# A decoder layer on eight cores: the order of four pieces of work and the cut of the last output

## Chip, cores and metric

The kernel runs on the 8 cores of one Trainium2 chip, one row of the batch to a core; the cores exchange nothing. The time is the device time of the slowest core, in microseconds (us). Each core has a TensorE (matmuls, "PE" in the profile; its weight loads are "PEld"), a VectorE ("DVE"), a ScalarE ("ACT"), a GpSimd ("POOL") and a SyncE ("SP"), which here issues the loads and stores.

## What is computed

One pre-norm decoder layer in f32 on 512 tokens of width 512 per core. Cut to what matters:

```python
x = x + self_attn(ln(x))    # 16 heads of 32, 8 kv heads, rope, causal softmax, @ wo
x = x + cross_attn(ln(x))   # latent queries q_c = q @ W_dq (192 wide), 64 context tokens,
                            # scores = nope part + rope part (q_c @ W_qr), band mask, @ W_o
x = x + ffn(ln(x))

def weight_quant(w):        # ternary weights
    scale = clip(mean(abs(w)), EPS)
    return clip(round(w / scale), -1, 1) * scale

def h_bitlinear(x, w):      # act_quant: 8 bits, one scale per token; fwht: Hadamard rotation
    return act_quant(fwht(x)) @ weight_quant(w).T

def ffn(x):                 # gate and up: 512 -> 2048, down: 2048 -> 512
    return h_bitlinear(silu(h_bitlinear(x, w_gate)) * h_bitlinear(x, w_up), w_down)
```

## The kernel before

The tokens lie in four tiles of 128 (`t` = 0 to 3), the width in four chunks of 128. Each engine has its own instruction list, written out by hand in program order; an engine takes its list strictly in order, and engines wait for one another on semaphores (`wait_ge(sems[name], count)`), which the helpers raise when an instruction is done. So what an engine does next is set by the order of calls in its block, and when it does it by the waits in those calls. `step` and `settle` are VectorE's waits for its own results. The eight banks of PSUM are handed on by `take(bank)`: TensorE waits there until the bank's last reader is through.

**Weights of the feed-forward part.** Gate, up and down weights (n = 0, 1, 2) pass in this order through one buffer `wst` in quarters of 1024 KB, loaded by SyncE in `load_ffn(n)`. A quarter of up is loaded when the same quarter of gate has been read for the last time (semaphore `gated`), a quarter of down when up's has (`ternary`). Gate and down become ternary by two passes per quarter: VectorE's `scaled(n, quarter)` (L1217, multiply and add a rounding constant, in place) and ScalarE's `rounded_signs(n, quarter)` (L920), which waits for the semaphore `scaled`. Up is done by ScalarE's `signs_and_sums(1, quarter)` (L895 and L901) and then VectorE's `ternary(1, quarter)` (L1211). ScalarE's `magnitudes(2, quarter)` sums the down weights as they come.

**Self-attention.** TensorE computes scores in 32 pieces j; ScalarE takes the exponentials (`pt`, L944), one per j, and in between does other work at fixed j: `rounded_signs(0, 0)` to `(0, 2)` behind j of `SIGNS_AT`, and `(0, 3)` behind the last exponential and a cast (`wqr_hi`, L1079). GpSimd and VectorE each add up half of the probabilities of a group of four pieces (`psum`; VectorE in `sum_probabilities(n)`, n = 0 to 6, L1261 and L1264), from which TensorE's `denominators` (L551) takes its input; the third denominators, of c = 2, wait for sum 5. VectorE's loop calls `normalise_heads(c)` (L1287, L1289) ahead of every second sum and `scaled(0, n - 3)` behind sums 4 to 6. Behind the last denominators ScalarE does `signs_and_sums(1, 0)` to `(1, 2)`, with a cast of the second half of the rotary query weights (`wqr1`, loaded by SyncE as `in_wqr1` behind the third quarter of up) between them, and then `evacuate_xt(4 + t)` (L883): it copies the transposes of the second layer norm out of PSUM, which TensorE's `latent_queries` reads.

**Cross-attention.** VectorE goes through `rotate_queries`, `ternary`, `mask_and_centre`, `denominators` and `cross_low` in a written order; TensorE goes through `rope_queries` (L591), scores, transposes and `cross_out`.

**Feed-forward.** TensorE loops over n = 4 t + g, 16 groups, and two turns more: `ffn_gate_up(t, (g,))` (L689), then `ffn_hidden_rotate` (L701) of the group two before, and with it the integers, transposes and rotations of other tiles. VectorE follows with `scaled_gate` (L1379), `hidden` (L1390, written to `hid`), `pair` (L1399, L1400), `high_half` (L1411, L1412), `sums_across` and `differences_across` (L1419, L1423), the per-token scales (`ffn_maximum2`, L1429, and `ffn_scales2`) and the integers of the last tile (L1449, L1453). GpSimd does part of the Hadamard butterflies (L1734, L1735). `ffn_down_transposes(t)` (L713) and `ffn_down(t)` (L726), 16 matmuls over 512 columns into one bank, make the output of tile t; VectorE's `ffn_out(t)` (L1465) scales it, adds the residual and raises `y`, for which SyncE's store of the tile waits.

## Time and profile before

| | |
|---|---|
| three runs | 331.63, 331.5, 329.52 us; median 331.5 |
| the profiled execution | 330.97 us; span of its slowest core (core 3) 329.0, cores 326.1 to 329.0 |
| TensorE | 306.7 us busy (93%), weight loads 227.1 (69%) |
| VectorE | 248.0 us (75%) |
| ScalarE | 165.4 us (50%) |
| GpSimd | 127.0 us (39%) |
| mean granted TensorE clock | 0.880 to 0.893 of full speed over the cores |

The span runs from the first to the last instruction of a core; the profiled execution's own time is 2.0 us longer. Busy times are sums over the whole span and mix stages in which different engines set the pace. The granted clock is the share of 2.4 GHz that TensorE was given; it is 1.00, 0.81 or 0.50 in most stretches.

### The profile page before, as it was taken

The numbers are of one execution on the slowest core, as the hardware profiler recorded it, in microseconds if no ns is written. First come the engines' busy times: TensorE is split into PE (matmuls) and PEld (weight loads), VectorE is DVE, ScalarE is ACT, GpSimd is POOL, SyncE is SP. The second block draws the span as 40 slices with busy tenths as digits, with TensorE's granted clock in tenths as the row PEclk, the third lists the DMA queues.
The fourth block names the chain that finished last, engine by engine and source line by source line (L and its number), as shares of the span: only waits on it lengthen the run. The fifth ranks groups of instructions, "written<-read, shape, count | busy, mean of one in ns | idle before, by whom it ended". The sixth has DMA issues, their size and how long they took to land.

```text
span 329.0 us, 5136 instructions; the slowest of 8 cores (326.1 to 329.0 us)
## 1 busy us (share of the span) xinstructions
PE 306.7 (93%) x2028; PEld 227.1 (69%) x2028; DVE 248.0 (75%) x345; ACT 165.4 (50%) x207; POOL 127.0 (39%) x107
## 2 busy tenths in 40 slices
PE   5999999999999999799999979998999999797875
PEld 5888988885433333134499979987879999795642
DVE  2588678878844989845546999897977679997993
ACT  1441211212489758688546550453466734657461
POOL 2368200001037838201615894405100666593500
PEclk9698888888888888578888997999999999999799
DMA  6987999999953016547000163030000000000002
GB/s 180 297 287 117 193 210 132 136 336 310 345 177 101 0 67 180 203 128 253 2 2 2 47 209 129 0 129 0 0 3 2 2 1 2 2 2 0 34 0 96
DMA packets 14023, 35.49 MB, mean 108 GB/s; under 512 B 1744, under 2 KB 2384, under 8 KB 12720
## 3 DMA queue, kind: packets, MB, share of 16 engines
q1 hardware_dynamic: 13344, 34.05, 38.4%
q0 software_dynamic: 656, 1.11, 1.3%
q8 instruction: 16, 0.26, 0.3%
q14 instruction: 7, 0.06, 0.1%
HBM read 29.07 MB, written 1.05 MB: 92 GB/s over the span
## 4 chain that ended last, share of the span: by engine, by line
PE 72%; DVE 16%; issue 5%; ACT 3%; DMA 1%; POOL 0%; SPq 0%; DVEq 0%; ACTq 0%
PE ps L689 7%; PE ps L503 5%; PE ps L560 5%; PE ps L521 5%; PE ps L534 5%; PE ps L591 4%; PE ps L701 4%; PE ps L474 3%; PE ps L584 3%; PE ps L586 3%; PE ps L585 3%; PE ps L576 3%; PE ps L493 3%; PE ps L448 2%; PE ps L406 2%
## 5 line engine op out<-in xcount | busy, mean ns | idle before, releaser
L1243 DVE TENSOR_REDUCE negmax<-ps 128x2 f32<-128x1024 f32 x32 | 38.5, 1222 | 8.5 <-PE ps L503 8.5
L944 ACT ACTIVATE pt<-ps 128x1024 f32<-128x1024 f32 x32 | 31.2, 1023 | 11.1 <-PE ps L521 11.0
L521 PEld LDWEIGHTS ps<-qs,ks 98*128 98x128 f32 x64 | 12.7, 227 | 20.6 <-ACT pt L944 14.3
L503 PE MATMUL ps<-ks,qs 96*128 96x512 f32 x64 | 26.6, 501 | 0.0
L521 PE MATMUL ps<-qs,ks 98*128 98x512 f32 x64 | 23.3, 485 | 1.7 <-ACT pt L944 0.9
L1675 POOL TENSOR_TENSOR psum<-pt,pt 128x1024 f32<-128x1024 f32 x4 | 10.1, 2534 | 28.6 <-ACT pt L944 14.6
L701 PE MATMUL ps<-had_sb,hid 128*128 128x128 f32 x128 | 18.7, 292 | 2.5 <-DVE hid L1390 2.5
L534 PE MATMUL ps<-pt,vw 128*32 128x512 f32 x128 | 20.8, 729 | 0.0
L991 ACT ACTIVATE sgate<-sg 128x512 f32<-128x512 f32 x16 | 10.1, 629 | 20.3 <-DVE sg L1379 20.2
L1287 DVE RECIPROCAL rcp<-ps 128x512 f32<-128x512 f32 x4 | 13.4, 3356 | 8.3 <-issue 5.4
L1681 POOL DMA_DIRECT2D qs<-rows x4 | 2.4, 594 | 44.8 <-ACT rows L935 44.8
L1697 POOL TENSOR_TENSOR vp_lo<-vp,vp_hi 128x512 fp32r<-128x512 f32 x8 | 17.1, 2176 | 4.4 <-ACT vp_hi L1096 4.4
L1734 POOL TENSOR_TENSOR hy<-hx 128x512 f32<-128x512 f32 x7 | 8.9, 1271 | 25.2 <-DVE hx L1400 25.2
L689 PE MATMUL ps<-fqT,up_w 128*128 128x128 bf16 x256 | 16.9, 219 | 1.8 <-DVE hid L1390 1.8
L701 PEld LDWEIGHTS ps<-had_sb,hid 128*128 128x128 f32 x128 | 16.4, 200 | 2.9 <-DVE hx L1400 2.6
L689 PE MATMUL ps<-fqT,gate_w 128*128 128x128 bf16 x256 | 16.9, 219 | 0.8 <-ACT fqT L982 0.8
L1615 POOL TENSOR_SCALAR vare<-mv 128x1 f32<-128x1 f32 x12 | 3.7, 312 | 35.5 <-DVE mv L1169 35.5
L560 PE MATMUL ps<-wo_sb,aT 128*128 128x512 f32 x32 | 17.1, 703 | 0.0
L689 PEld LDWEIGHTS ps<-fqT,gate_w 128*128 128x128 fp8e4 x256 | 15.2, 98 | 2.1 <-ACT fqT L982 1.0
L1714 POOL TENSOR_TENSOR ex<-ex,xrec 128x1024 f32<-128x1024 f32 x4 | 9.5, 2393 | 18.1 <-DVE xrec L1341 18.1
L689 PEld LDWEIGHTS ps<-fqT,up_w 128*128 128x128 fp8e4 x256 | 14.9, 98 | 2.1 <-DVE hid L1390 2.1
L726 PE MATMUL ps<-down_w,f2qT 128*128 128x512 fp8e4 x64 | 14.5, 379 | 1.3 <-ACT f2qT L1021 1.1
(201 smaller groups left out, 842.7 us busy)
## 6 DMA issues: line engine op xcount, KB each, us to landing
wox_sb<-in_wox SPq DMA_DIRECT2D x8, 512.0 KB, 12.5
wst<-in_gateT SPq DMA_DIRECT2D x4, 1024.0 KB, 11.5
wst<-in_upT SPq DMA_DIRECT2D x4, 1024.0 KB, 6.3
wst<-in_downT SPq DMA_DIRECT2D x4, 1024.0 KB, 6.2
qs<-parts SPq DMA_DIRECT2D x24, 128.0 KB, 10.7
wuqT_sb<-in_wuqT SPq DMA_DIRECT2D x2, 768.0 KB, 11.3
ks<-parts SPq DMA_DIRECT2D x12, 128.0 KB, 8.7
xcur<-in_x SPq DMA_DIRECT2D x4, 256.0 KB, 4.9
```

Of the source, the lines that this page charges most:

```text
L503: mm = pe.matmul(ps[:, b0 + u, :], qs[0:96, h + u, t * P:(t + 1) * P], ks[0:96, h // 2, :], start=True, stop=True)
L521: mm = pe.matmul(ps[:, b0 + u, :], ks[0:98, pair, kt * P:(kt + 1) * P], qs[0:98, 2 * pair + u, :], start=True, stop=True)
L534: mm = pe.matmul(ps[HD * strip:HD * (strip + 1), b, :], vw[:, kt, g * HD:(g + 1) * HD], pt[(8 * c + 2 * kt + strip // 2) % 8][:, 512 * (st ...
L560: mm = pe.matmul(ps[:, t + 2, :], aT[:, c, t * P:(t + 1) * P], wo_sb[:, c, :], start=c == 0, stop=c == KC - 1)
L591: mm = pe.matmul(to, a, b, start=n == 0, stop=stop and n == len(pairs) - 1)
L689: mm = pe.matmul(ps[:, b, u * P:(u + 1) * P], w[:, c, f:f + P], fqT[:, t % 2, c, :], start=c == 0, stop=c == KC - 1)
L701: mm = pe.matmul(ps[:, b, u * P:(u + 1) * P], hid[t % 2][:, 4 * g + u, :], had_sb[:, 0, 0:P].bitcast(F32), start=True, stop=True)
L726: mm = pe.matmul(ps[:, DOWN_BANK[t], :], f2qT[:, k, :], down_w[:, k, :], start=k == 0, stop=k == FC - 1)
L944: act.activation(pt[j % 8][:, :], ps[:, b0:b0 + 2, :].rearrange("p b q -> p (b q)"), ACT.Exp, scale=SELF_SCALE).then_inc(sems["probs"], 1)
L1243: dve.tensor_reduce(negmax[:, t, h:h + 2], ps[:, b0:b0 + 2, :], AX.X, ALU.max, negate=True).then_inc(sems["smax"], 1)
L1287: step(dve.reciprocal(rcp[:, :], ps[:, b + 1, :]))
L1697: pool.tensor_tensor(to, whole, hi.bitcast(F32), ALU.subtract).then_inc(sems[name + "_lo"], 1)
```

## The change

Four edits, all in the order of work, and one in the size of the last instructions.

1. End of self-attention: VectorE's scalings of gate quarters 1, 2 and 3 stood behind sums 4, 5 and 6. Scaling 1 now stands behind sum 5, scalings 2 and 3 behind the last `normalise_heads`. ScalarE's `rounded_signs(0, 1)` moves from behind j = 26 to behind j = 28, and rounding 2 from behind j = 29 to behind the last exponential and the cast, ahead of rounding 3.
2. Cross-attention: VectorE's `ternary(1, 2)` moves from ahead of `rotate_queries(1)` to behind `denominators(0)`.
3. Feed-forward: `ffn_down(0)` moves from behind the third group of the last tile (g = 2) to behind the loop's turn n = 16, that is behind the last gate and up products and the hidden rotation of group 14. VectorE's `ffn_out(0)` and `pair(3, 1)` move behind the maximum and scales of tile 2.
4. The last output (t = 3) is made in two halves of 256 columns, the second in a bank of its own, with two passes of VectorE and two stores.

```diff
--- before.py
+++ after.py
@@ -55,7 +55,7 @@
 
 OUTPUTS_AT = [2, 6, 10, 14]
 SUMS_AT = [3, 7, 11]
-SIGNS_AT = [23, 26, 29]
+SIGNS_AT = [23, 28]
 
 
 MAXIMA_AT = 2
@@ -75,6 +75,7 @@
 HIDDEN_BANK = [5, 6, 5, 6]
 DOWN_T_BANK = [[0, 7], [1, 3], [2, 4], [5, 6]]
 DOWN_BANK = [0, 7, 0, 7]
+LAST_BANK = 1
 
 SEMAPHORES = """
 x_in0 x_in1 x_in2 x_in3 in_ident in_ctx in_wk in_wq in_wv in_rope in_wuk in_wuqT0 in_wuqT1 in_wuv in_wox0 in_wox1 in_wox2 in_wox3
@@ -257,6 +258,10 @@
                 return "f2intT", 2 * t + half + 1 if t < NT - 1 else 2 * t + 1
             return "f2intT_tail", 1
 
+        def output_parts(t):
+
+            return (slice(0, D // 2), slice(D // 2, D)) if t == NT - 1 else (slice(0, D),)
+
         def wait_for(engine, name, count):
             engine.wait_ge(sems[name], count)
 
@@ -363,9 +368,10 @@
             load("in_rope_x", (ropex_sb[:, :, :], rope_cross))
             load_ffn(2)
             for t in range(NT):
-                sp.wait_ge(sems["y"], t + 1)
-                sp.dma_start(out[t * P:(t + 1) * P, :], xcur[:, t, :]).then_inc(sems["store"], 16)
-            sp.wait_ge(sems["store"], 16 * NT)
+                for part, cols in enumerate(output_parts(t)):
+                    sp.wait_ge(sems["y"], t + part + 1)
+                    sp.dma_start(out[t * P:(t + 1) * P, cols], xcur[:, t, cols]).then_inc(sems["store"], 16)
+            sp.wait_ge(sems["store"], 16 * (NT + 1))
 
         @block.tensor
         def _(pe):
@@ -718,14 +724,18 @@
             def ffn_down(t):
                 if t == 0:
                     pe.wait_ge(sems["downed"], 4)
-                take(DOWN_BANK[t])
-                for half in range(2):
-                    wait_for(pe, *transposed_ready(t, half))
-                    for c in range(8):
-                        k = 8 * half + c
-                        mm = pe.matmul(ps[:, DOWN_BANK[t], :], f2qT[:, k, :], down_w[:, k, :], start=k == 0, stop=k == FC - 1)
-                mm.then_inc(sems["down_ps"], 1)
-                reader[DOWN_BANK[t]] = ("y", t + 1)
+                for part, cols in enumerate(output_parts(t)):
+                    b = LAST_BANK if part else DOWN_BANK[t]
+                    take(b)
+                    for half in range(2):
+                        if cols.start == 0:
+                            wait_for(pe, *transposed_ready(t, half))
+                        for c in range(8):
+                            k = 8 * half + c
+                            mm = pe.matmul(ps[:, b, cols], f2qT[:, k, :], down_w[:, k, cols], start=k == 0,
+                                           stop=k == FC - 1)
+                    mm.then_inc(sems["down_ps"], 1)
+                    reader[b] = ("y", t + part + 1)
 
 
 
@@ -861,7 +871,7 @@
                     ffn_rotate(t + 2)
                 if t == NT - 1 and g == 0:
                     ffn_down_transposes(0, (0, 1))
-                if t == NT - 1 and g == 2:
+                if n == FG * NT:
                     ffn_down(0)
             ffn_down_transposes(1, (0, 1))
             ffn_down(1)
@@ -1071,7 +1081,8 @@
             act.wait_ge(sems["st_ps"], 2 * H)
             act.wait_ge(sems["in_wqr0"], 16)
             act.copy(wqr_hi[0][:, :], wqr0[:, :]).then_inc(sems["wqr_hi"], 1)
-            rounded_signs(0, 3)
+            for quarter in (2, 3):
+                rounded_signs(0, quarter)
             act.wait_ge(sems["pv"], 4 * KC)
             act.wait_ge(sems["den"], KC)
             signs_and_sums(1, 0)
@@ -1461,9 +1472,11 @@
                                 ).then_inc(sems["f2intT_tail"], 1)
 
             def ffn_out(t):
-                dve.wait_ge(sems["down_ps"], t + 1)
-                dve.scalar_tensor_tensor(xcur[:, t, :], ps[:, DOWN_BANK[t], :], f2s[:, t, 5:6], xcur[:, t, :],
-                                         ALU.mult, ALU.add).then_inc(sems["y"], 1)
+                for part, cols in enumerate(output_parts(t)):
+                    dve.wait_ge(sems["down_ps"], t + part + 1)
+                    b = LAST_BANK if part else DOWN_BANK[t]
+                    dve.scalar_tensor_tensor(xcur[:, t, cols], ps[:, b, cols], f2s[:, t, 5:6], xcur[:, t, cols],
+                                             ALU.mult, ALU.add).then_inc(sems["y"], 1)
 
             for t in range(NT):
                 dve.wait_ge(sems[f"x_in{t}"], 16)
@@ -1503,9 +1516,11 @@
                 sum_probabilities(n)
                 if n < 4:
                     copy_outputs(4 + n)
-                else:
-                    scaled(0, n - 3)
+                elif n == 5:
+                    scaled(0, 1)
             normalise_heads(KC - 1)
+            scaled(0, 2)
+            scaled(0, 3)
             for t in range(NT):
                 dve.wait_ge(sems["wo_ps"], t + 1)
                 dve.tensor_tensor(xcur[:, t, :], ps[:, t + 2, :], xcur[:, t, :], ALU.add).then_inc(sems["x1"], 1)
@@ -1521,9 +1536,9 @@
             for quarter in range(2):
                 ternary(1, quarter)
             mask_and_centre(0)
-            ternary(1, 2)
             rotate_queries(1)
             denominators(0)
+            ternary(1, 2)
             mask_and_centre(1)
             denominators(1)
             ternary(1, 3)
@@ -1583,10 +1598,10 @@
                     pair(t, 0)
             hidden(NT - 1, FG - 1)
             ffn_maximum2(2, 0)
-            ffn_out(0)
-            pair(NT - 1, 1)
             ffn_maximum2(2, 1)
             ffn_scales2(2)
+            pair(NT - 1, 1)
+            ffn_out(0)
             high_half(NT - 1)
             sums_across(NT - 1)
             differences_across(NT - 1)
```

## Rows read from the trace of the kernel before

**Rows 1.** The page, part 4: shares of the chain that ended last, by engine.

```profile
PE 72%; DVE 16%; issue 5%; ACT 3%; DMA 1%; POOL 0%; SPq 0%; DVEq 0%; ACTq 0%
```

**Rows 2.** Timeline 104 to 136: start, us, engine, line, operation, [idle before <-releaser].

```profile
114.15 2.80 DVE L1261 TENSOR_TENSOR psum<-psum,pt 128x1024 f32<-128x1024 f32 x1
...
127.55 3.17 POOL L1666 TENSOR_TENSOR psum<-psum,pt 128x1024 f32<-128x1024 f32 x1
...
128.43 3.38 DVE L1217 TENSOR_SCALAR wst<-wst,wthr 128x2048 f32<-128x2048 f32 x1
...
134.19 1.28 DVE L1217 TENSOR_SCALAR wst<-wst,wthr 128x2048 f32<-128x2048 f32 x1
...
134.42 1.93 PE L551 MATMUL ps<-psum,ones 128*32 128x512 f32 x8 [2.25 <-DVE psum L1264]
```

**Rows 3.** Timeline 136 to 186, end of self-attention and start of cross-attention.

```profile
144.03 2.01 ACT L920 ACTIVATE gate_w<-wst,unmagic 128x2048 fp8e4<-128x2048 f32 x1
...
147.26 1.91 ACT L895 ACTIVATE up_w<-wst 128x2048 fp8e4<-128x2048 f32 x1 [1.22 <-issue]
...
150.66 0.69 DVE L1289 TENSOR_TENSOR aT<-ps,rcp 128x512 f32<-128x512 f32 x1
...
152.00 1.05 ACT L1079 CAST wqr_hi<-wqr 128x1024 fp32r<-128x1024 f32 x1 [0.79 <-DMA wqr<-in_wqr]
...
164.73 0.59 ACT L883 COPY xT<-ps 128x512 f32<-128x512 f32 x1 [4.00 <-PE ps L389]
```

**Rows 4.** DMA issues 144 to 165: KB each, median us from issue to landing.

```profile
wst<-in_upT SPq DMA_DIRECT2D x1, 1024.0 KB, 8.2
wqr<-in_wqr SPq DMA_DIRECT2D x1, 512.0 KB, 4.7
```

**Rows 5.** Windows: busy us of PE, PEld, DVE, ACT, POOL, then clock, DMA share, GB/s.

```profile
134.00:136.00 2.00, 1.58 (x8) 0.23 (x8) 1.47 (x2) 0.76 (x1) 0.00 (x0) 0.51 0.39 98
...
166.00:168.00 2.00, 2.00 (x18) 2.00 (x17) 0.84 (x2) 0.39 (x1) 0.92 (x2) 0.81 0.00 0
199.00:201.00 2.00, 2.00 (x11) 2.00 (x10) 2.00 (x7) 0.00 (x0) 0.00 (x0) 0.50 0.79 275
```

**Rows 6.** Timeline 186 to 216 of VectorE and TensorE, in cross-attention.

```profile
193.19 3.39 DVE L1211 SCALAR_TENSOR_TENSOR up_w<-wst,wthr,up_w 128x2048 fp8e4<-128x2048 f32 x1
...
196.50 0.41 DVE L1300 TENSOR_TENSOR xc<-ps,ropex_sb 128x256 f32<-128x256 f32 x1
...
197.29 0.39 PE L591 MATMUL ps<-qc,wqr_hi 128*128 128x256 f32 x1 [1.81 <-DVE xs L1301]
...
209.43 2.26 DVE L1211 SCALAR_TENSOR_TENSOR up_w<-wst,wthr,up_w 128x2048 fp8e4<-128x2048 f32 x1
```

**Rows 7.** Timeline 290 to 332, the last tile of the feed-forward part.

```profile
297.42 1.27 POOL L1735 TENSOR_TENSOR hx<-hy 128x512 f32<-128x512 f32 x1
...
299.26 0.69 DVE L1379 TENSOR_TENSOR sg<-ps,gsc 128x512 f32<-128x512 f32 x1 [2.35 <-PE ps L689]
...
300.47 1.22 DVE L1419 TENSOR_TENSOR hy<-hx 128x1024 f32<-128x1024 f32 x1
...
303.93 0.68 DVE L1390 TENSOR_TENSOR hid<-sgate,ps 128x512 f32<-128x512 f32 x1
...
304.76 2.05 PE L701 MATMUL ps<-had_sb,hid 128*128 128x128 f32 x8 [2.46 <-DVE hid L1390]
...
306.92 0.69 DVE L1399 TENSOR_TENSOR hx<-hx,ps 128x512 f32<-128x512 f32 x1 [0.51 <-PE ps L701]
...
320.62 1.29 PE L713 MATMUL ps<-ident_b,f2q 128*128 128x128 bf16 x16 [1.12 <-DVE f2q L1453]
...
322.11 3.61 PE L726 MATMUL ps<-down_w,f2qT 128*128 128x512 fp8e4 x16 [0.19 <-DVE f2qT L1460]
...
325.76 0.75 DVE L1465 SCALAR_TENSOR_TENSOR xcur<-ps,f2s,xcur 128x512 f32<-128x512 f32 x1 [3.14 <-PE ps L726]
```

**Rows 8.** DMA issues of the whole span: the stores of the output.

```profile
out<-xcur SPq DMA_DIRECT2D x4, 256.0 KB, 2.0
```


## The prediction

> **What bounds the kernel now.** I read the page first: the chain that ended last is 72% TensorE and 16% VectorE [rows 1], so an edit pays only where another engine makes TensorE wait, or lies on the chain itself. Then I read the chain and the timeline in the four places that the diff touches.
> At the end of self-attention TensorE waits 2.25 us for VectorE's second probability sum before it starts the third denominators at 134.42; ahead of that sum VectorE spends 3.38 us on a scaling of the gate's weights [rows 2]. After the last denominators TensorE runs the output projection, and ScalarE works through the up weights from 147.26 to 160.73, then sits idle 4.00 us until the first transposes of the second layer norm reach it at 164.73 [rows 3]. In cross-attention VectorE is busy without a gap, and TensorE waits 1.81 us for it, behind a ternary pass of 3.39 us [rows 6]. At the end the last gate product comes after the first down product, VectorE waits 2.35 us for it, TensorE later waits 2.46 us for the last hidden tile, and after a last wait of 0.51 us, at 306.92, the chain is VectorE alone up to the last transposes [rows 7].
>
> **The part at the end of attention: what leaves VectorE.** Scaling 1 moves from ahead of sum 5 to behind it, scalings 2 and 3 behind the last normalisation. The tempting figure is the whole 3.38 us. The rows say less: GpSimd's sum lasts from 127.55 to 130.72, and VectorE's scaling, begun at 128.43, ends 1.1 us after it; alone the same scaling takes 1.28. A VectorE sum of the same kind, at 114.15 and likewise beside GpSimd, took 2.80 [rows 2]. The sum that now starts at 128.43 inherits the wait: it ends about 131.8. The two sums take 2.6 us now, from the scaling's end at 131.81 to 134.42, so the second ends 1.3 later, and the denominators start near 133.1: 1.3 us won. The Trainium skill ("GPSIMD Engine Reference", section "1. Specifications") has the two engines share SBUF interfaces where a VectorE instruction has two SBUF inputs or runs in a two-port mode. By that rule the inherited wait is as sure as the old one; without it the sum would take its undisturbed time, and 3.3 us would be won.
> Against this stands ScalarE: its second rounding (2.0 us a piece, [rows 3]) now lies between the last but three and the last but two exponential, where TensorE waits for the latter, while two roundings later in this stretch are gone. Walking exponentials and products through in order gives 0.5 us where TensorE's clock had stood, and 2.1 where it had fallen and now stands. I take 1.3 us won, bounds -0.5 (a new fall of the clock) and 2.1.
>
> **The same part: what is queued behind it.** Call T the moment the last denominators let ScalarE go, 147.26 now. Roundings 2 and 3 wait for scalings that stand behind the last reciprocal and product, which end at 151.35, T + 4.1 [rows 3]. So rounding 2 starts at T + 4.1 + 1.28 = T + 5.4, and the two end at T + 9.3. ScalarE, done with its exponentials and one cast, has nothing else: the queue is in order, and behind the roundings stand the up weights, which took 13.47 us with a wait of 0.79 in them, so 12.7 of work. It gets through at T + 22.0 and only then evacuates the transposes; before it did so at T + 17.5. That is 4.5 us late after all 4.00 us of slack are used up.
> SyncE's queue moves too: the third up quarter waits for rounding 2, and behind it stands the second half of the rotary query weights, which ScalarE wants between its up quarters. Now both are issued about T + 7.4. ScalarE asks for it at T + 13.3. At 4.7 us from issue, as now, it lands without a wait; behind a transfer that needs 8.2 us when shared it lands at T + 15.6 [rows 4]. I take 1.2 us, bounds 0 and 2.3. The loads of the last up quarter and of the rotary table shift with it, and are wanted more than 10 us later.
> Sum: 4.5 + 1.2 - 1.3 = 4.4 us later for the first latent queries, bounds 2.4 and 7.3. From there TensorE is the chain for 15 us, so it is paid in full.
> The clock comes on top. TensorE would stand idle some 5 us ahead of the latent queries. After its wait of 2.25 us the granted clock was 0.51 from 134, and after the wait of 1.81 it was 0.50 from 199; around 166 it is 0.81 [rows 5]. So a fall to the lower level (1.2 GHz) is likely. Four us at 0.50 instead of 0.81 cost 4 x (1 - 0.50/0.81) = 1.5 us; six cost 2.3. I take 1.6, bounds 0 and 2.4. This part: **+6.0 us**.
>
> **The ternary pass.** Pass 2 moves behind the second half of the rotary queries and the first denominators. It runs at 3.39 us where it is now and pass 3 at 2.26 [rows 6]; the difference is GpSimd, which is through with its low parts by the new place. VectorE's work is otherwise the same and stays gapless, so I take 1.0 us won. TensorE loses its wait of 1.81 us, but gets others later (transposes that wait for GpSimd's normalisation). The down weights' third quarter is loaded only when pass 2 is done, some 6 us later than now; its magnitudes stand on ScalarE ahead of an evacuation that the low parts need. In place of the 8.2 us of a load that others shared [rows 4] I take it to be alone and to fit. Bounds: 1.5 won, and 1.2 lost where it does not fit or the clock falls.
>
> **The down product behind the last gate products.** The first down product takes as long as the last, 3.61 us [rows 7]. Without it ahead, the last gate product is there before VectorE has finished the token's scales at about 296.9 (the wait of 2.35 ends at 299.26), so scaling and hidden tile 14 follow at once. The next bound is GpSimd's butterfly, which ends at 298.69; from there the order is sums, differences, pair, last hidden tile, 3.46 us in the present trace (the tile starts at 303.93). So the tile starts about 302.2: 1.7 us won. TensorE fills the time with the moved product, 299.2 to 302.8, so the hidden rotation that took 2.05 us at the low clock, after 2.46 us of idleness, starts at once. VectorE's order (maximum, scales, pair, then the output) loses 0.4 of the 0.51 it now waits for that rotation. The last integers come **2.1 us** earlier: all between is VectorE's own. Bounds: 2.3 and, if the butterfly is late, 0.3.
> What is late next: TensorE finishes the third down product earlier and then waits about 1.9 us for the last integers instead of 1.12 [rows 7]. A wait of that length let the clock fall in cross-attention. I take +0.4, bounds 0 and 1.4.
>
> **The last output in halves.** Two runs of 16 matmuls of 256 columns instead of one of 512: the columns are the same, 3.61 us, plus some 0.2 for twice the instructions (estimate). The last output pass shrinks from 0.75 us over 512 columns [rows 7] to about 0.45; one over 256 took 0.41 [rows 6]. The store lands 2.0 us after its issue for 256 KB [rows 8]; half the bytes can win 0 to 0.4. The first half's pass and store hide under the second product. I take **-0.4**, bounds -0.7 and +0.2. The new bank was released long before.
>
> **The sum.** 6.0 - 1.0 - 2.1 + 0.4 - 0.4 = +2.9 us. The profiled execution took 330.97 us with a span of 329.0, so 333.9; the median of the runs shown is 331.5, half a microsecond above it. Forecast: **334.0 us**. One per cent, 3.3 us, is about what a measurement of this kernel can tell from no change.
>
> **The rivals.**
> *The clock pays it back (faster).* A long pause on all eight cores could end the state in which TensorE is granted 0.81. If the latent queries then ran at 1.00, the 15 us of TensorE work would lose up to 15 x 0.19 = 2.8 us, of which about 1.9 lie on the chain where VectorE doesn't hold it. With no wait for the rotary weights and 2.1 us won ahead, the first part is 4.5 - 2.1 - 1.9 = +0.5; with -1.2, -2.3 and -0.5 for the rest, 327.5. It decides in the stretch after 165. Against it: the clock came back from 0.50 to 0.81, not to 1.00, after the wait at 134. Chance 0.13. The Trainium skill ("TensorE: Matmul & The Clock Gate", section "Seeing it yourself") ties a third rate of 13/16 to the matmul load of several cores of a die and lets it hold while that load lasts. By that rule a pause would end it; the trace shows the rate, and no pause of such length beside it.
> *ScalarE late and the clock low (slower by over 1%).* Rotary weights 2.1 us late, 2.4 us for the clock, the late down weights in place of the gain in cross-attention (+0.3), 1.3 for the clock under the last product: 4.5 + 2.1 - 1.0 + 2.4 + 0.3 - 2.1 + 1.3 - 0.4 = +7.1, 338.1. Any two of these suffice for more than one per cent. Chance 0.27.
> *The moved product brings nothing.* If VectorE, not the gate product, holds the last tile, 0.3 us is won in place of 2.1, and the time is 335.8. For it: VectorE is 0.3 us or less from being gapless in this stretch. Against: the waits of 2.35 and 2.46 us. Chance 0.1.
>
> **How the numbers follow.** The forecast as such, 331 to 336.5, has 0.5, and is spread over both sides of one per cent. Faster by over 1% comes from the first rival, most of it: 0.1. Slower by over 1%: the second, most of the third, and a third of the forecast's own: 0.43. The rest, 0.47, is no change. For eight times in ten the range goes to 329.0 below and 338.5 above.
>
> **What the changed profile would show.** ScalarE idle for about 8 us between the cast and rounding 2, no idleness ahead of the evacuation, and TensorE idle some 5 us ahead of the latent queries, then a low granted clock: the first part. A wait of about 1 us, not 2.25, ahead of the third denominators. Pass 2 at about 2.3 us. No wait of TensorE ahead of the last hidden rotation, and VectorE's wait of 0.51 gone. Two last outputs of about 0.45 us. The forecast is wrong if ScalarE's roundings turn out not to wait for the last normalisation, if the pause leaves the clock high, or if the wait for the rotary weights is long.

## The result, and the profile after

The changed kernel takes **334.8 us** (median of 6 runs, 333.8 to 336.8) against 330.6 us (6 runs, 329.5 to 331.6): a ratio of **1.0127, 95% interval 1.0087 to 1.0167**. That is slower by 1.3%, 0.8 us above the forecast. The profiled execution took 335.0 us; its slowest core, core 1, has a span of 332.9 us, where that of before had 329.0.

The chain that ended last is less TensorE's (72% before, [rows 1]), and more ScalarE's (3% before) and DMA's (1% before):

```profile
PE 66%; DVE 18%; ACT 6%; DMA 4%; issue 3%; POOL 3%; SPq 0%; DVEq 0%; ACTq 0%
```

The end of self-attention, from the timeline of core 1 (start, us, engine, line, operation, [idle before <- releaser]); it answers to [rows 2, 3]:

```profile
128.23 3.16 POOL L1681 TENSOR_TENSOR psum<-psum,pt 128x1024 f32<-128x1024 f32 x1
...
129.28 3.19 DVE L1272 TENSOR_TENSOR psum<-psum,pt 128x1024 f32<-128x1024 f32 x1
...
132.58 1.23 DVE L1275 TENSOR_TENSOR psum<-psum,pt 128x1024 f32<-128x1024 f32 x1
...
133.95 1.26 PE L557 MATMUL ps<-psum,ones 128*32 128x512 f32 x8 [1.12 <-DVE psum L1275]
...
136.91 1.99 ACT L930 ACTIVATE gate_w<-wst,unmagic 128x2048 fp8e4<-128x2048 f32 x1
...
139.87 0.83 PE L527 MATMUL ps<-qs,ks 98*128 98x512 f32 x2 [1.46 <-ACT pt L954]
...
141.66 1.04 ACT L1083 CAST wqr_hi<-wqr 128x1024 fp32r<-128x1024 f32 x1
...
151.48 2.47 DVE L1228 TENSOR_SCALAR wst<-wst,wthr 128x2048 f32<-128x2048 f32 x2
152.79 3.90 ACT L930 ACTIVATE gate_w<-wst,unmagic 128x2048 fp8e4<-128x2048 f32 x2 [10.09 <-DVE wst L1228]
...
163.14 1.05 ACT L1090 CAST wqr_hi<-wqr 128x1024 fp32r<-128x1024 f32 x1 [2.62 <-DMA wqr<-in_wqr]
...
171.77 1.05 ACT L893 COPY xT<-ps 128x512 f32<-128x512 f32 x2
172.48 6.62 PE L582 MATMUL ps<-xT,wdq_sb 128*128 128x128 f32 x32 [6.51 <-ACT xT L893]
```

Read it downwards. The third denominators wait 1.12 us instead of 2.25, but the rounding at 136.91 then makes TensorE wait 1.46 us for the next exponential. ScalarE idles 10.09 us until the two scalings are there, then 2.62 us for the rotary weights, and reaches the transposes at 171.77 without any idle time in front of them, where it had 4.00 us to spare. TensorE idles 6.51 us ahead of the first latent queries.

TensorE's clock around it, from windows of core 1 (busy us of PE, PEld, DVE, ACT, POOL, then granted clock, DMA share, GB/s); it answers to [rows 5]:

```profile
134.00:136.00 2.00, 2.00 (x11) 0.89 (x12) 1.68 (x2) 0.01 (x1) 0.28 (x1) 0.81 0.43 180
140.00:142.00 2.00, 2.00 (x10) 0.61 (x14) 0.54 (x1) 1.99 (x3) 0.00 (x0) 0.58 0.42 139
172.50:174.50 2.00, 2.00 (x9) 2.00 (x10) 0.00 (x0) 0.33 (x1) 0.00 (x0) 0.50 0.03 8
178.50:180.50 2.00, 1.91 (x17) 1.70 (x16) 0.73 (x2) 1.30 (x3) 0.00 (x0) 0.96 0.00 0
```

There are two falls. The first, on its way down to 0.50 (1.2 GHz) in the window at 140, stands behind the wait of 1.46 us. It came on cores 0, 1, 2, 4 and 5, which took 13.25 to 13.37 us from the third denominators to the output projection; on cores 3, 6 and 7 the clock stayed at 0.81, and they took 12.06. The second, behind the long pause, came on all eight cores. Core 1 is at 0.50 until 178 us and then soon at 1.00. How the clock comes back is seen better on core 4, whose pause was shorter (4.33 us); the last two windows are of core 3 of before, which has no such pause:

```profile
174.00:176.00 2.00, 2.00 (x16) 1.83 (x15) 0.52 (x2) 1.52 (x4) 0.00 (x0) 0.81 0.00 0
180.00:182.00 2.00, 2.00 (x20) 2.00 (x19) 1.69 (x6) 1.71 (x2) 1.74 (x1) 0.96 0.00 0
...
180.00:182.00 2.00, 2.00 (x13) 1.83 (x12) 1.05 (x4) 1.31 (x4) 0.13 (x1) 0.81 0.00 0
182.00:184.00 2.00, 2.00 (x19) 1.95 (x17) 1.93 (x3) 2.00 (x5) 2.00 (x2) 0.97 0.00 0
```

It comes back to 0.81, and goes to 1.00 at about 180 us, as it does in before: on every core of both profiles it reaches 1.00 between 179 and 183 us. So the pause did not end the state of 0.81.

The moved ternary pass and the last tile, from the timeline of core 1; they answer to [rows 6, 7]:

```profile
208.10 2.26 DVE L1222 SCALAR_TENSOR_TENSOR up_w<-wst,wthr,up_w 128x2048 fp8e4<-128x2048 f32 x1
...
304.01 1.28 POOL L1750 TENSOR_TENSOR hx<-hy 128x512 f32<-128x512 f32 x1
...
305.31 1.23 DVE L1430 TENSOR_TENSOR hy<-hx 128x1024 f32<-128x1024 f32 x1 [0.62 <-POOL hx L1750]
...
308.79 0.68 DVE L1401 TENSOR_TENSOR hid<-sgate,ps 128x512 f32<-128x512 f32 x1
...
311.14 1.05 PE L707 MATMUL ps<-had_sb,hid 128*128 128x128 f32 x8
...
325.06 1.29 PE L719 MATMUL ps<-ident_b,f2q 128*128 128x128 bf16 x16 [0.58 <-DVE f2q L1464]
...
326.54 3.71 PE L735 MATMUL ps<-down_w,f2qT 128*128 128x256 fp8e4 x32 [0.19 <-DVE f2qT L1471]
...
330.29 0.48 DVE L1478 SCALAR_TENSOR_TENSOR xcur<-ps,f2s,xcur 128x256 f32<-128x256 f32 x1 [1.26 <-PE ps L735]
```

GpSimd's butterfly at 304.01 stands 6.59 us behind that of before (297.42), VectorE's sums 4.84 (300.47), the last transposes 4.44 (320.62): the last tile gives back 2.15 us between these cores.

**Stages.** Cores differ by some us ahead of the place where the change begins, so I cut each core's timeline at eight starts and take the median of each stage over the 8 cores of the profiled execution: second to third denominators (den 2-3); from there to the output projection (proj); to the first latent queries (latent); to up's first ternary pass (pass 0); from the first mask, which follows pass 0 after 6.16 us everywhere, to the first scaled gate group (cross); to the last transposes (ffn); to the end of the last output (out); to the end of the span (store).

| kernel | den 2-3 | proj | latent | pass 0 | cross | ffn | out | store |
|---|---|---|---|---|---|---|---|---|
| before | 14.47 | 11.55 | 18.52 | 16.75 | 58.76 | 72.94 | 5.88 | 2.47 |
| after | 13.34 | 13.25 | 25.30 | 17.44 | 57.70 | 71.12 | 5.70 | 2.14 |
| difference | -1.13 | +1.70 | +6.78 | +0.69 | -1.06 | -1.82 | -0.18 | -0.33 |

The sum of the differences is +4.65 us; the median span of the cores went from 327.05 to 331.45.

Two things must be known for the experiments. They ran on other chips, where TensorE was granted 1.00 in most of the stretch in which it had 0.81 here, so stages and times compare only among themselves. And some executions show single cores or a die at a lower mean clock and are slower by it, so the ratios below leave these executions out, the times are medians of all, and the column "cores" is the median span of all cores whose mean clock was above 0.94 in all runs of the kernel, beside the same of before on that chip.

### The profile page after: what moved, and what is told of

Read it like the earlier page. It is cut to its first block, busy times and chain, and to the rows that moved or that the text cites. A ratio compares the mean times of both kernels' runs of the same rounds, so it can differ in the third digit from the quotient of the medians.

```text
span 332.9 us, 5170 instructions; the slowest of 8 cores (328.0 to 332.9 us)
## 1 busy us (share of the span) xinstructions
PE 304.6 (92%) x2044; PEld 224.9 (68%) x2044; DVE 249.0 (75%) x346; ACT 165.1 (50%) x207; POOL 125.3 (38%) x107
## 3 DMA queue, kind: packets, MB, share of 16 engines
HBM read 29.07 MB, written 1.05 MB: 90 GB/s over the span
## 4 chain that ended last, share of the span: by engine, by line
PE 66%; DVE 18%; ACT 6%; DMA 4%; issue 3%; POOL 3%; SPq 0%; DVEq 0%; ACTq 0%
PE ps L695 7%; PE ps L509 5%; PE ps L527 4%; PE ps L540 4%; PE ps L590 4%; PE ps L592 3%; PE ps L591 3%; PE ps L597 3%; PE ps L582 3%; PE ps L480 3%; PE ps L707 3%; PE ps L499 3%; PE ps L454 2%; DMA wqr<-in_wqr 2%; PE ps L412 2%
## 5 line engine op out<-in xcount | busy, mean ns | idle before, releaser
L527 PEld LDWEIGHTS ps<-qs,ks 98*128 98x128 f32 x64 | 12.6, 226 | 21.8 <-ACT pt L954 15.3
L540 PE MATMUL ps<-pt,vw 128*32 128x512 f32 x128 | 21.6, 754 | 0.0
L1690 POOL TENSOR_TENSOR psum<-pt,pt 128x1024 f32<-128x1024 f32 x4 | 10.1, 2527 | 29.1 <-ACT pt L954 14.7
L1298 DVE RECIPROCAL rcp<-ps 128x512 f32<-128x512 f32 x4 | 13.4, 3356 | 10.1 <-PE ps L557 9.7
L1001 ACT ACTIVATE sgate<-sg 128x512 f32<-128x512 f32 x16 | 10.1, 628 | 19.4 <-DVE sg L1390 19.3
L707 PE MATMUL ps<-had_sb,hid 128*128 128x128 f32 x128 | 17.8, 282 | 1.1 <-ACT hx L1008 1.1
L1729 POOL TENSOR_TENSOR ex<-ex,xrec 128x1024 f32<-128x1024 f32 x4 | 11.5, 2881 | 17.6 <-DVE xrec L1352 17.6
L695 PEld LDWEIGHTS ps<-fqT,up_w 128*128 128x128 fp8e4 x256 | 14.8, 98 | 3.5 <-DVE hid L1401 3.5
L707 PEld LDWEIGHTS ps<-had_sb,hid 128*128 128x128 f32 x128 | 15.6, 192 | 1.5 <-ACT hx L1008 1.3
L582 PE MATMUL ps<-xT,wdq_sb 128*128 128x128 f32 x64 | 10.4, 338 | 6.5 <-ACT xT L893 6.5
L1712 POOL TENSOR_TENSOR vp_lo<-vp,vp_hi 128x512 fp32r<-128x512 f32 x8 | 15.1, 1920 | 3.2 <-ACT vp_hi L1107 3.2
L735 PE MATMUL ps<-down_w,f2qT 128*128 128x512 fp8e4 (+1 forms) x80 | 14.6, 336 | 1.7 <-ACT f2qT L1031 1.5
## 6 DMA issues: line engine op xcount, KB each, us to landing
wst<-in_gateT SPq DMA_DIRECT2D x4, 1024.0 KB, 12.1
```

What stands on the lines that cost most here:

```text
L527: mm = pe.matmul(ps[:, b0 + u, :], ks[0:98, pair, kt * P:(kt + 1) * P], qs[0:98, 2 * pair + u, :], start=True, stop=True)
L540: mm = pe.matmul(ps[HD * strip:HD * (strip + 1), b, :], vw[:, kt, g * HD:(g + 1) * HD], pt[(8 * c + 2 * kt + strip // 2) % 8][:, 512 * (st ...
L582: mm = pe.matmul(ps[:, 6 + m, i * P:(i + 1) * P], wdq_sb[:, c, m * P:(m + 1) * P], xT[:, c, t * P:(t + 1) * P], start=c == 0, stop=c == KC ...
L695: mm = pe.matmul(ps[:, b, u * P:(u + 1) * P], w[:, c, f:f + P], fqT[:, t % 2, c, :], start=c == 0, stop=c == KC - 1)
L707: mm = pe.matmul(ps[:, b, u * P:(u + 1) * P], hid[t % 2][:, 4 * g + u, :], had_sb[:, 0, 0:P].bitcast(F32), start=True, stop=True)
L735: mm = pe.matmul(ps[:, b, cols], f2qT[:, k, :], down_w[:, k, cols], start=k == 0, stop=k == FC - 1)
```

## The experiments

| kernel | time, before (us) | ratio, interval | cores, before (us) |
|---|---|---|---|
| attention part alone | 333.6, 316.7 | 1.0445, 1.035 to 1.054 | 322.8, 310.1 |
| change without it | 316.3, 316.7 | 0.9976, 0.991 to 1.004 | 307.1, 310.1 |
| early scalings | 326.2, 316.7 | none given | 308.2, 310.1 |
| rotary weights first | 325.5, 316.7 | 1.020, 1.010 to 1.030 | 316.5, 310.1 |
| ternary pass alone | 316.6, 317.0 | 0.9975, 0.991 to 1.004 | 309.6, 310.1 |
| down product alone | 318.8, 317.0 | none given | 307.9, 310.1 |
| halves alone | 317.1, 317.0 | 1.0057, 1.002 to 1.010 | 309.9, 310.1 |
| early scalings and rotary weights first | 314.1, 317.0 | none given | 307.4, 310.1 |
| the same, rounding in the gap | 314.5, 319.2 | **0.9864, 0.977 to 0.996** | 306.1, 311.0 |
| matmuls in the pause | 323.2, 319.2 | 1.024, 1.016 to 1.032 | 317.2, 311.0 |
| changed kernel again | 327.2, 316.7 | 1.042, 1.029 to 1.055 | 319.0, 309.4 |

Their stages, as above:

| kernel | den 2-3 | proj | latent | pass 0 | cross | ffn | out | store |
|---|---|---|---|---|---|---|---|---|
| attention part alone | 13.12 | 12.10 | 23.30 | 17.11 | 58.73 | 72.65 | 5.89 | 2.44 |
| change without it | 14.26 | 11.47 | 15.34 | 14.71 | 57.73 | 71.13 | 5.71 | 2.18 |
| early scalings | 13.11 | 12.15 | 15.67 | 14.76 | 57.73 | 71.12 | 5.71 | 2.13 |
| rotary weights first | 13.13 | 12.16 | 22.47 | 17.16 | 57.74 | 71.12 | 5.71 | 2.15 |
| ternary pass alone | 14.25 | 10.56 | 15.34 | 14.69 | 57.73 | 73.26 | 5.88 | 2.47 |
| down product alone | 14.24 | 11.38 | 15.34 | 14.71 | 58.81 | 71.13 | 5.88 | 2.47 |
| halves alone | 14.25 | 10.71 | 15.34 | 14.70 | 58.78 | 72.65 | 5.71 | 2.14 |
| early scalings, weights first | 13.11 | 12.10 | 15.34 | 14.70 | 57.74 | 71.13 | 5.70 | 2.14 |
| the same, rounding in the gap | 13.12 | 10.88 | 15.34 | 14.71 | 57.73 | 71.13 | 5.70 | 2.16 |
| matmuls in the pause | 13.11 | 12.10 | 24.30 | 15.48 | 57.72 | 71.12 | 5.71 | 2.13 |
| changed kernel again | 13.12 | 12.09 | 24.62 | 17.16 | 57.72 | 71.13 | 5.71 | 2.14 |

### The attention part alone

```diff
-SIGNS_AT = [23, 26, 29]
+SIGNS_AT = [23, 28]
...
-                else:
-                    scaled(0, n - 3)
+                elif n == 5:
+                    scaled(0, 1)
             normalise_heads(KC - 1)
+            scaled(0, 2)
+            scaled(0, 3)
```

together with the roundings behind the cast, as in the change; the rest as before.

> The kernel before with the attention part of the change alone (first rounding behind exponential 23, second behind 28, third and fourth behind the cast; scalings 2 and 3 behind the last normalisation). Theory (ScalarE late): the whole loss is this part. In the changed kernel, medians over the cores put the first latent queries 7.5 us and the first mask 7.9 us later than before, so this kernel takes 330.6 + 7.9 = about 338.5 us, ScalarE idles 8 to 10 us between the cast and the third rounding, and TensorE idles 5 to 7 us ahead of the latent queries. Rival (the parts lean on each other: the moved ternary pass delays cross-attention or the moved product eats a gain): this part costs less than 5 us alone, 335 or less. Rival (the clock pays it back): the time between the first latent queries and the first mask shrinks by 2 us or more, and the loss stays below 5.5 us.

Its time rises by 4.5%, and the whole loss is in it: 322.8 against 310.1 us for a core, where the whole change has 319.0 against 309.4. ScalarE's rows in core 4, its slowest (timeline):

```profile
144.77 3.89 ACT L920 ACTIVATE gate_w<-wst,unmagic 128x2048 fp8e4<-128x2048 f32 x2 [7.87 <-DVE wst L1218]
...
155.73 1.04 ACT L1080 CAST wqr_hi<-wqr 128x1024 fp32r<-128x1024 f32 x1 [3.23 <-DMA wqr<-in_wqr]
...
164.36 1.05 ACT L883 COPY xT<-ps 128x512 f32<-128x512 f32 x2
```

The wait is 7.9 us, and the rival of a cost below 5 us falls. The rival that the clock pays it back can't be tested where the clock is 1.00 anyway; on the first chip the stage "pass 0" decides against it, with 17.44 us after and 16.75 before. The absolute time that I expected, 338.5, was for cores at 0.81 and doesn't apply; the loss, 12.7 us a core, is larger than the 7.9 that I expected from there, which led to the last experiment.

### The change without it

> The changed kernel with the attention part undone: the moved ternary pass, the moved down product and the halves remain. Theory: these three win 1.1 + 1.9 + 0.5 us as medians over the cores say, so about 327.1 us, against 330.6 before and 334.8 for the whole change. Its two parts and the first experiment add up to the whole change within 1 us. Rival (the last stretch won only because the tile came late, with GpSimd and the down weights further ahead than before): 329 us or more.

```diff
-SIGNS_AT = [23, 28]
+SIGNS_AT = [23, 26, 29]
...
-            for quarter in (2, 3):
-                rounded_signs(0, quarter)
+            rounded_signs(0, 3)
...
-                elif n == 5:
-                    scaled(0, 1)
+                else:
+                    scaled(0, n - 3)
             normalise_heads(KC - 1)
-            scaled(0, 2)
-            scaled(0, 3)
```

A core wins 3.0 us (310.1 to 307.1; 3.5 expected); with the first experiment's 12.7 lost that makes 9.7, and the whole change lost 9.6 a core in the last one. The time, 0.9976, can't tell the gain from nothing: it is that of the slowest of 8 cores, and in one execution these differ by up to 12 us. With TensorE at 1.00 the output projection ends sooner, and ScalarE has only this much idle time left where it had 4.00 at 0.81 (timeline, core 1):

```profile
146.06 0.59 ACT L893 COPY xT<-ps 128x512 f32<-128x512 f32 x1 [1.73 <-PE ps L395]
```

### Early scalings

```diff
                 elif n == 5:
                     scaled(0, 1)
+                elif n == 6:
+                    scaled(0, 2)
+                    scaled(0, 3)
             normalise_heads(KC - 1)
-            scaled(0, 2)
-            scaled(0, 3)
```

> The changed kernel with scalings 2 and 3 one step earlier on VectorE: behind the last probability sum, ahead of the last normalisation, where VectorE waits 6.9 us for TensorE anyway. Nothing else is touched. Theory (ScalarE's roundings wait for scalings that stand behind the last normalisation): the wait of 10.1 us between the cast and the third rounding is gone, ScalarE reaches the evacuation in time, the first latent queries come 17 to 18 us behind the output projection's start as before (25 now), the clock doesn't fall there, and the time is about 327.5 us, 7 us below the changed kernel. Rival (the two roundings behind the cast are themselves the delay: ScalarE's work is only shifted behind the exponentials): ScalarE is still 2 to 4 us late at the evacuation, 330 to 332 us. Rival (clock and rotary weights alone): 333 us or more.

This moves two calls one step up in VectorE's list, into its wait of 6.9 us ahead of the last reciprocal, and takes the loss away: 308.2 us a core, 10.8 below the changed kernel's 319.0, 15.7 us from the projection to the latent queries instead of 24.6; the clock fell behind it on core 0 alone (16.4 us to pass 0, the others 14.7 to 14.8). (The expected 327.5 is again for cores at 0.81; the 6 cores that ran at a mean clock near 0.89 have a median of 323.9, where 34 of the changed kernel have 331.2.) In core 0 (timeline):

```profile
130.94 3.89 ACT L930 ACTIVATE gate_w<-wst,unmagic 128x2048 fp8e4<-128x2048 f32 x2
...
141.66 1.04 ACT L1090 CAST wqr_hi<-wqr 128x1024 fp32r<-128x1024 f32 x1 [2.99 <-DMA wqr<-in_wqr]
...
150.29 1.05 ACT L893 COPY xT<-ps 128x512 f32<-128x512 f32 x2
```

The roundings start with no wait. What stays late in this core is the rotary weights.

### Rotary weights first

```diff
-            load_ffn(1, (0, 1, 2))
+            load_ffn(1, (0, 1))
...
             load("in_wqr1", (wqr1[:, :], wqr[P:2 * P, :]))
-            load_ffn(1, (3,))
+            load_ffn(1, (2, 3))
```

> The changed kernel with the load of the second half of the rotary query weights ahead of the third up quarter in SyncE's queue. Nothing else is touched. Theory (ScalarE's late arrival is 10.1 us of waiting for the scalings, less the slack, plus 2.0 to 3.3 us for these weights on six cores): the wait for the weights is gone, the wait for the scalings stays, the latent queries come about 2.5 us earlier, and the time is about 332.5 us. Rival (the transfer is hidden anyway, or the up quarter that now comes second makes ScalarE wait as long): 334 to 335 us.

In core 0 (timeline):

```profile
139.19 3.90 ACT L930 ACTIVATE gate_w<-wst,unmagic 128x2048 fp8e4<-128x2048 f32 x2 [9.29 <-DVE wst L1228]
...
146.83 1.03 ACT L1090 CAST wqr_hi<-wqr 128x1024 fp32r<-128x1024 f32 x1
...
155.44 1.05 ACT L893 COPY xT<-ps 128x512 f32<-128x512 f32 x2
```

The wait for the weights is gone, that for the scalings stays. Cores take 316.5 us, 2.5 below the 319.0 of the changed kernel, and the stage "latent" is 2.2 us shorter (22.47 against 24.62): the second term of the forecast, by itself.

### Three single parts

The ternary pass:

```diff
             mask_and_centre(0)
-            ternary(1, 2)
             rotate_queries(1)
             denominators(0)
+            ternary(1, 2)
```

> The kernel before with the moved ternary pass alone. Theory: pass 2 takes 2.3 us instead of 3.4 because GpSimd is through with its low parts, and TensorE loses the wait ahead of the second rotary queries: 1.0 to 1.2 us won, seen between the first mask and the first scaled gate group. Rival (the down weights' third quarter, loaded later, makes ScalarE late for an evacuation): nothing won, or up to 1 us lost.

The stage "cross" takes 57.73 us instead of 58.8: 1.05 won. The down product:

```diff
-                if t == NT - 1 and g == 2:
+                if n == FG * NT:
                     ffn_down(0)
...
             ffn_maximum2(2, 0)
-            ffn_out(0)
-            pair(NT - 1, 1)
             ffn_maximum2(2, 1)
             ffn_scales2(2)
+            pair(NT - 1, 1)
+            ffn_out(0)
```

> The kernel before with the moved first down product and VectorE's order behind it, alone. Theory: VectorE's wait of 2.35 us for the last gate product goes, GpSimd's butterfly is the next bound, and 1.8 to 2.2 us are won between the first scaled gate group and the last transposes. Rival (the gain needs the other parts, or the product that now runs late delays the second down product): less than 1 us won.

The stage "ffn" takes 71.13 us instead of 72.65 to 73.26: 1.5 to 2.1 won. The halves, with `output_parts` and `LAST_BANK` as in the change:

```diff
+            return (slice(0, D // 2), slice(D // 2, D)) if t == NT - 1 else (slice(0, D),)
```

> The kernel before with the last output in halves, alone. Theory: from the start of the last down product to the end of VectorE's last output 4.2 us instead of 4.4, and the store behind it some 0.3 us shorter: 0.3 to 0.6 us won, which is inside what three rounds can tell from nothing. Rival (twice the matmuls cost more than the shorter tail gives): 0 to 0.3 us lost.

"out" and "store" together take 7.85 us instead of 8.35: 0.5 won. None of the three is resolved by its time, and that of the halves even says 0.6% slower with an interval that leaves out 1, against 0.2 us won by the median core. Its stages show no place for a loss; what made its slowest cores slower stays open.

### Both cures, and the rounding in the gap

```diff
-            load_ffn(1, (0, 1, 2))
+            load_ffn(1, (0, 1))
...
-            load_ffn(1, (3,))
+            load_ffn(1, (2, 3))
...
+                elif n == 6:
+                    scaled(0, 2)
+                    scaled(0, 3)
             normalise_heads(KC - 1)
-            scaled(0, 2)
-            scaled(0, 3)
```

> The changed kernel with scalings 2 and 3 ahead of the last normalisation and the second half of the rotary query weights loaded ahead of the third up quarter. Theory (what is left of the loss with the early scalings alone is ScalarE's wait of 0.7 to 3.0 us for these weights): no core waits for them, the evacuation comes 14.5 to 15 us behind the output projection's start on every core, and the median span of undisturbed cores is that of the kernel without the attention part or up to 1 us below it (the third denominators start earlier), some 3 to 4 us below the kernel before. Rival (the up quarters now come late in their place): ScalarE waits for the second or third up quarter instead, and nothing is won against the early scalings alone.

The early scalings and the load order together: no stage of the attention part behind "proj" differs from the kernels without it any more, and 307.4 us a core is not below the 307.1 of the change without the attention part. The 1.13 us won ahead of the third denominators are given back behind them. ScalarE's rows in core 2 of this kernel (timeline) show where:

```profile
125.65 1.02 ACT L954 ACTIVATE pt<-ps 128x1024 f32<-128x1024 f32 x1 [4.84 <-PE ps L527]
126.57 1.99 ACT L930 ACTIVATE gate_w<-wst,unmagic 128x2048 fp8e4<-128x2048 f32 x1
128.47 2.86 ACT L954 ACTIVATE pt<-ps 128x1024 f32<-128x1024 f32 x3
```

ScalarE idles 4.84 us, takes exponential 28, and only then does the rounding, while TensorE needs the next exponential. So:

```diff
-SIGNS_AT = [23, 28]
+SIGNS_AT = [23, 27]
```

> The changed kernel with scalings 2 and 3 ahead of the last normalisation, the rotary query weights ahead of the third up quarter, and the second rounding ahead of exponential 28 instead of behind it, where ScalarE waits 3 to 5 us for TensorE. Theory (the 1.1 us that the earlier third denominators win are given back because the rounding behind exponential 28 holds up the last three, and the last products behind them): from the third denominators' start to the output projection 10.2 to 10.6 us instead of 12.1, the gain of 1.1 us ahead of it stays, and the median core span is 1.5 to 2 us below that with the rounding behind 28 (307.4), that is about 305.5 where TensorE is granted 0.97, 4.5 us below the kernel before. Rival (TensorE's last products wait for something else, the values or the clock): 12 us stay, and the span stays at 307.4.

Core 1 of this kernel (timeline):

```profile
121.93 2.00 ACT L930 ACTIVATE gate_w<-wst,unmagic 128x2048 fp8e4<-128x2048 f32 x1 [2.82 <-DVE wst L1228]
...
123.97 1.94 ACT L954 ACTIVATE pt<-ps 128x1024 f32<-128x1024 f32 x2
...
129.34 3.90 ACT L930 ACTIVATE gate_w<-wst,unmagic 128x2048 fp8e4<-128x2048 f32 x2
```

The rounding now ends as TensorE's scores arrive. From the third denominators to the projection it takes 10.9 us (10.2 to 10.6 expected) instead of 12.1. On three cores each, the clock stayed at 1.00 through this stretch; there it takes 10.1 us, and in the changed kernel 10.7 (its second run below). So 0.6 us is the shorter wait for the exponential (0.9 us instead of 1.8), and the rest is the clock, which on the other cores falls to 0.50 somewhere in it. This version is faster than before, 0.9864 with an interval of 0.977 to 0.996, cores 306.1 against 311.0; the changed kernel, beside before on its own chip, was slower.

### Matmuls in the pause

```diff
             transposes_of_xn(5, 5)
+            warm_up(26, 6)
             pe.wait_ge(sems["in_wdq"], 16)
```

> The changed kernel with 26 matmuls on constants behind the second transposes of the second layer norm, where TensorE would stand idle 6 to 7 us for ScalarE; they write a bank that the latent queries overwrite. Nothing else is touched. Theory (part of the price of ScalarE's delay is TensorE's clock, which falls to 0.50 in the idle time and stays there for the first latent queries): the clock stays up, and from the first latent query to the first up pass it takes 14.7 us, as in the kernels without the delay at a mean clock of 0.97, instead of 17.2; the span shrinks by 2 to 2.5 us, to about 316.7 where the changed kernel's is 319.1, while ScalarE's wait and its late evacuation stay. Rival (this stretch is long because VectorE or the late weights set its pace): 17.2 us stay.

The cores split. In four of them, 1, 3, 4 and 6, ScalarE's wait for the rotary weights was 0.4 to 1.8 us and TensorE idled little behind the added matmuls; there the latent queries to pass 0 took 14.8 us. In the other four, 0, 2, 5 and 7, one had a wait of 1.7 and three of 3.2 to 4.0 us, and it took 16.2 to 16.8. TensorE's rows of core 1, then core 0 (timeline):

```profile
155.12 3.81 PE L582 MATMUL ps<-xT,wdq_sb 128*128 128x128 f32 x32 [1.98 <-ACT xT L894]
...
159.85 5.81 PE L582 MATMUL ps<-xT,wdq_sb 128*128 128x128 f32 x32 [5.26 <-ACT xT L894]
```

and their windows in the same order:

```profile
155.00:157.00 2.00, 1.88 (x17) 1.91 (x18) 0.00 (x0) 0.46 (x1) 0.00 (x0) 1.00 0.00 0
...
159.00:161.00 2.00, 1.15 (x5) 1.19 (x6) 0.00 (x0) 1.19 (x4) 0.00 (x0) 0.50 0.00 0
```

After 1.98 us of idleness the clock is 1.00 and the 32 matmuls take 3.81 us, after 5.26 it is 0.50 and they take 5.81. The idleness alone doesn't sort the cores: core 6 had 3.06 us of it and is among the first four, core 2 had 2.93 and is among the others. Behind the pause, then, the clock costs 17.16 - 14.7 = 2.5 us of the loss on these chips, and no more: ScalarE's late arrival stays without it (24.3 us in "latent").

### The changed kernel again

No edit; the whole change as printed above, on a chip that grants 0.97.

> The changed kernel as it is, beside the kernel before on the same chip, to see what it costs where TensorE is granted 0.97 on average. Theory (ScalarE's arrival hangs on VectorE and ScalarE, whose durations don't change with TensorE's clock, while the work that hides it, TensorE's output projection, shrinks with a higher clock: 14.0 us instead of 17.1): the loss is larger than the 4.2 us measured at a mean clock of 0.89: 12 us for the attention part less 3.2 for the rest, about 8.5 to 9 us, a ratio of 1.028, and the median core span is about 319. Rival (the loss is TensorE's idle time and clock, and the same share of the time at any clock): a ratio of 1.013, about 314.

At a mean clock of 0.97 the same change loses 9.6 us a core (319.0 against 309.4, 3.1%; 8.5 to 9 us expected), and 4.2% in time, with an interval of 2.9 to 5.5% where 2.8% was expected. The rival of an equal share falls. From the projection to the latent queries it takes 24.6 us beside 25.3 at the lower clock: ScalarE's side hardly changes, while the old order of this part needs 15.3 there (as in the three single parts) instead of 18.5.

## Why the prediction came out as it did

**The forecast held**: 334.0 against 334.8, and the mechanism with the largest price was the one named. That it came so near is in part luck. The sum said +2.9 us, and measured are +4.2 in time and +4.65 in stages; 334.0 started from an execution of 330.97, 0.4 above the median that before has over six runs, and terms that came out too high stand against terms that came out too low. Its terms, against the stage table (after minus before):

- *Queued behind the last normalisation: 4.5 + 1.2 = +5.7; measured +6.8.* ScalarE's roundings waited as worked out (T + 5.5 us against T + 5.4, with T = 147.28), and the early scalings show that this is the cause. The rest is the rotary weights: I took a wait of 1.2 us with bounds 0 and 2.3; the slowest core had 2.62, six of eight cores 2.0 to 3.3, five of them above the bound. A long wait here was one of the forecast's own signs of being wrong. The end of the range in which the up quarter issued just ahead shares the transfer was the one to take, not the middle. Loading the weights first wins 2.2 to 2.5 us.
- *What leaves VectorE: -1.3; measured -1.13 + 1.70 = +0.6.* **This step failed**: I took 1.3 us won, and the loss lies just outside the bound of 0.5. The wait at the third denominators shrank as forecast, by 1.13 us, and the sum inherited its neighbour's delay: 3.19 us beside GpSimd's, where the next one, at 132.58, took 1.23 without. The Trainium skill ("GPSIMD Engine Reference", section "1. Specifications") has VectorE and GpSimd contend for shared SBUF interfaces where a VectorE instruction has two SBUF inputs, as this sum has; the 3.19 us agree. But the rounding behind exponential 28 makes TensorE wait 1.46 us, and the new fall of the clock, which I had kept for the bound, came on five of eight cores. Case by case the walk was right to about half a us: where the clock stood at 0.81 in both kernels (core 6) 0.1 us was won and 0.5 forecast; where it had fallen in before and now stands (core 3) 1.7 and 2.1; where it falls only now (core 2) 1.0 was lost, with a bound of 0.5. What was wrong was to take the middle of these cases. One position earlier the rounding gives 1.2 us back.
- *The clock: +1.6; measured +0.7 ("pass 0").* It fell to 0.50 and came back to 0.81, as said, and the first rival fell: the pause didn't end the state of 0.81. But the clock goes to 1.00 at about 180 us in both kernels, and what comes 7.35 us later (-1.13 + 1.70 + 6.78) does so much more of its work there. By an estimate from these numbers that saves 7.35 x (1 - 0.81) = 1.4 us, most of what lies between the measured 0.7 and the full price of 2.5, where 1.00 is the level all along. The forecast had no such step in it.
- *Ternary pass: -1.0; measured -1.06.* Pass 2 took 2.26 us; the down weights' quarter was in time.
- *Down product: -2.1; measured -1.8 (2.15 between the two slowest cores).* The last hidden tile starts at 308.79, which less 6.59 us is 302.2, the forecast to a tenth. One detail was wrong: the hidden rotation doesn't start at once, it waits for the moved product and begins 0.2 us sooner than before (311.14 less 6.59, against 304.76), but runs 1.05 us instead of 2.05 since the clock didn't fall (1.00 from 310 to 312).
- *Clock under the last product: +0.4; measured 0.* Measured against the last integers the third product ends later, not earlier, as the first now stands in front of it; TensorE waits 0.58 us for them, not 1.9, and the clock is 1.00.
- *Halves: -0.4; measured -0.5.* The estimate of 0.2 us for twice the instructions had no row behind it; the last product takes 3.71 us instead of 3.61, so 0.1.

The rival of a late ScalarE with a low clock everywhere came true in its first half (weights 1.4 us later than forecast), not in its second. The rival that the moved product brings nothing fell: alone it wins 1.5 to 2.1 us.

## What to carry to other kernels

A step that is moved behind a later one on its own engine drags every queue that waits for it: follow the waiting engine's list to the end, and the loads behind it, before counting what its old place gains. Idle time of a waiting engine (6.9 us on VectorE, 3 to 5 us on ScalarE here) is often one line away, so try the neighbouring positions first. And slack that comes from TensorE's duration shrinks when the clock is higher: a loss of 1.3% at 0.89 was 4.2% at 0.97. Of the 5 us a core between the two, 2.5 are this slack (the loss in "latent" is 9.3 us instead of 6.8), and 1.8 are the clock behind the pause, at its full price there.

## What the hardware did that I had not expected

The granted clock isn't one of a chip or even of a die: in one of the first runs of the changed kernel cores 0 and 1 had a mean of 0.968 while cores 2 and 3 beside them had 0.894 and 0.891, and on the other chips 0.97 was the rule for all eight under the same load. The Trainium skill ("TensorE: Matmul & The Clock Gate", section "Seeing it yourself") has the limiter take a whole die while the load lasts; the level of 0.81 agrees, its reach doesn't. Nor did a pause of 4.3 to 7.2 us on each of the eight cores end it, while at about 180 us it ended with TensorE busy for all of 2.00 us (core 3 of before, 182 to 184).

Where the clock is the same, most stages repeat to 0.1 us between kernels and chips (71.12 or 71.13 us for "ffn" in every kernel with the moved product); what scatters is ahead of the second denominators, where no edit stands, and "proj", where the clock falls on some cores and not on others (11.08 to 12.69 us in before). Stage lengths told parts of half a us apart that whole times couldn't.
